# Value products of a causal attention made for two query tiles at a time, every second step

**Trace summary.** The page is one execution under the profiler, slowest core; times in us unless marked ns, Lnnn a source line. Parts: engine busy times, 40 slices in busy tenths (PEclk is TensorE's granted clock), DMA queues, the critical chain, the costliest instruction groups (busy, mean ns, idle before and its releaser), DMA issues. The chain is left out here.

```text
span 1758.9 us, 36739 instructions
## 1 busy us (share of the span) xinstructions
PE 1485.0 (84%) x11896; PEld 1129.9 (64%) x11896; DVE 1070.8 (61%) x2084; ACT 886.3 (50%) x1922; POOL 721.0 (41%) x432
## 2 busy tenths in 40 slices
PE   4799999999999999999999999999558702857780
PEld 2577777777777777777777777777446402645550
DVE  5466676666766656666666666676559307458613
ACT  2466666666666666666666666666313201212210
POOL 2543344433445334453334543344221753122474
PEclk8799999999999999999999999999858856976755
DMA  6110000000000000000000000000160333012136
GB/s 233 52 34 17 16 16 16 22 27 16 16 16 16 33 16 16 16 16 33 16 16 16 16 33 16 16 16 16 25 169 12 59 49 81 1 44 60 45 37 152
DMA packets 73988, 67.28 MB, mean 38 GB/s; under 512 B 13536, under 2 KB 64736, under 8 KB 73696
## 3 DMA queue, kind: packets, MB, share of 16 engines
q1 hardware_dynamic: 64736, 58.96, 11.0%
q0 software_dynamic: 9216, 7.87, 3.2%
HBM read 29.85 MB, written 20.19 MB: 28 GB/s over the span
## 5 line engine op out<-in xcount | busy, mean ns | idle before, releaser
L613 ACT ACTIVATE probs<-S,negmax 128x640 f32<-128x640 f32 (+7 forms) x512 | 379.7, 742 | 348.0 <-DVE negmax L700 332.8
L700 DVE TENSOR_REDUCE negmax<-S 128x1 f32<-128x640 f32 (+7 forms) x512 | 386.2, 754 | 261.1 <-PE S L459 256.2
L752 POOL TENSOR_TENSOR KL<-KT,KH 64x1024 fp32r<-64x1024 f32 x132 | 324.4, 2457 | 107.6 <-ACT KH L572 92.4
L476 PE MATMUL TP<-ident,probs 128*128 128x128 f32 x2320 | 355.2, 280 | 9.1 <-ACT PT L589 8.4
L476 PEld LDWEIGHTS TP<-ident,probs 128*128 128x128 f32 x2320 | 256.6, 141 | 159.0 <-issue 144.7
L489 PE MATMUL O<-PT,V 128*64 128x128 f32 x4668 | 313.1, 279 | 0.0
L456 PE MATMUL S<-KH,Q 128*128 128x512 f32 (+3 forms) x768 | 302.0, 393 | 10.6 <-POOL KL L752 10.6
L745 POOL TENSOR_TENSOR Q<-QT,Q 64x1024 fp32r<-64x1024 f32 x66 | 156.6, 2373 | 360.2 <-ACT Q L572 338.1
L677 DVE COPY PT<-TP 128x512 f32<-128x512 f32 (+3 forms) x386 | 203.3, 555 | 152.2 <-PE TP L476 148.7
L489 PEld LDWEIGHTS O<-PT,V 128*64 128x64 f32 x4668 | 250.9, 137 | 20.5 <-issue 5.6
L456 PE MATMUL S<-KL,Q 128*128 128x512 f32 (+3 forms) x768 | 255.6, 345 | 0.0
(11 more groups left out here) (178 smaller groups left out, 1734.2 us busy)
## 6 DMA issues: line engine op xcount, KB each, us to landing
xb<-XT SPq DMA_DIRECT2D x32, 512.0 KB, 3.2
zbuf<-zero_tile SPq DMA_DIRECT2D x16, 528.0 KB, 5.2
z_f<-zbuf SPq DMA_DIRECT2D x16, 512.0 KB, 7.3
wqk<-wqk_in SPq DMA_DIRECT2D x32, 128.0 KB, 2.0
table<-xn_f SPq DMA_DIRECT2D x8, 512.0 KB, 4.0
wu<-wu_in SPq DMA_DIRECT2D x33, 64.0 KB, 2.7
X<-x_in SPq DMA_DIRECT2D x4, 512.0 KB, 5.8
keyrow_f<-keyrow_in SPq DMA_DIRECT2D x4, 512.0 KB, 6.0
```

Source lines behind the costliest of these rows:

```text
L476: last = nc.tensor.transpose(TP[n % 2][:, (k - a) * P:(k - a + 1) * P], probs[:, h, pi % 2, k * P:(k + 1) * P], ident[:, :])
L613: nc.scalar.activation(probs[:, h, i % 2, 0:w], S[h][:, 0:w], ACT.Exp, bias=negmax[:, i % 2, h:h + 1], accum_out=rowsum[:, u, i, h:h + 1]) ...
L700: nc.vector.tensor_reduce(out=negmax[:, i % 2, h:h + 1], in_=S[h][:, 0:(i + 1) * P], op=ALU.max, axis=AX.X, negate=True).then_inc(max_read ...
L752: nc.gpsimd.tensor_tensor(KL[rows, par, h, :], KT[OWN[h], :], KH[OWN[h], par, h, :].bitcast(F32), ALU.subtract).then_inc(k_split, 1)
```

**Timings so far.**

| | us |
|---|---|
| median of 3 runs (lowest, highest) | 1755.75 (1754.21, 1761.07) |
| profiled execution, its time | 1760.68 |
| profiled execution, its span | 1758.9 |
| TensorE busy in the span | 1485.0 (84%) |
| VectorE, ScalarE, GpSimd busy | 1070.8, 886.3, 721.0 |
| value products (L489), busy on TensorE | 313.1, 4668 records |
| transposes of probabilities (L476), busy on TensorE | 355.2, 2320 records |

**Computes.**

```python
x = x + attn_a(layernorm(x)); x = x + ffn(layernorm(x)); x = x + attn_b(layernorm(x)); x = x + ffn(layernorm(x))
# attn_a
q, k, v = (xn @ w).reshape(bs, n, 16, 64)            # q * 1/sqrt(64), k * 1/sqrt(64)
dot = jnp.where(causal, einsum('bqhd,bkhd->bhqk', q, k), -inf)
att = softmax(dot, axis=-1)
out = einsum('bhqk,bkhd->bqhd', att, v).reshape(bs, n, h * hd)
return out @ w_u + b_u
```

**Modification.**

`PT` gets four buffers instead of two, indexed by the tile modulo 4. The value products of tiles `two` and `two + 1` (two even) are made together in the odd step i, with `two = (i - 3) % 8`: for the key tiles that both have, one product of 256 moving columns instead of two of 128; for the last key tile, one of 128. The even steps have no value products. `summed` counts blocks of two tiles, four in a pass (`SUMS`), and the waits for it are renumbered.

```diff
--- before.py
+++ after.py
@@ -246,7 +246,7 @@
         KL = sb("KL", [P, 2, 2, N], F32R)
         V = sb("V", [P, 2, BT, P])
         probs = sb("probs", [P, 2, 2, N])
-        PT = sb("PT", [P, 2, 2, N])
+        PT = sb("PT", [P, 2, 4, N])
         OT = sb("OT", [P, N])
         YT = sb("YT", [P, T])
         zero_tile = sb("zero_tile", [P, 2 * ZR * C // P // ZPARTS])
@@ -333,6 +333,8 @@
 
 
         ONE = 1
+        SUM0 = 2
+        SUMS = BT // 2
         EXP0 = 2
 
         def load_all(block):
@@ -357,7 +359,7 @@
                 nc.gpsimd.memset(V[:, 1, :, :], 0.0)
                 nc.gpsimd.memset(OT[:, :], 0.0)
                 nc.gpsimd.memset(zero_tile[:, :], 0.0)
-                nc.gpsimd.memset(PT[:, :, 0, :], 0.0)
+                nc.gpsimd.memset(PT[:, :, 2, :], 0.0)
                 nc.gpsimd.memset(rowsum[:, 1, :, :], 1.0)
 
                 for tile in (picks.row_of, picks.expert_of, picks.earlier):
@@ -432,7 +434,7 @@
         @block.tensor
         def _(pe):
             pe.sem_inc(run_turned, ONE)
-            pe.sem_inc(summed, ONE)
+            pe.sem_inc(summed, SUM0)
             pe.wait_ge(pair_loaded[0], 32)
             pe.wait_ge(cst_loaded, 32)
             for n, (kind, half, _) in enumerate(FIRST):
@@ -479,16 +481,27 @@
 
             def sum_values(j, u, i):
 
-                pi, pu = (i - 2) % BT, (u if i >= 2 else 1 - u)
+                two, pu = (i - 3) % BT, (u if i >= 2 else 1 - u)
                 pe.wait_ge(pt_dve, ONE + (2 * j + u) * EV_PAIR + ev_count(i - 2))
                 pe.wait_ge(pt_act, ONE + (2 * j + u) * EV_PAIR + ev_count(i - 2))
-                if pi % GT == 0:
-                    pe.wait_ge(o_copied, 2 * (2 * j + u) + 1 + pi // GT)
-                for k in range(pi + 1):
+                if two % GT == 0:
+                    pe.wait_ge(o_copied, 2 * (2 * j + u) + 1 + two // GT)
+                at = two % GT * P
+
+                def product(h, k, a, b, start, stop):
+                    cols = slice(at + a * P, at + b * P)
+                    return nc.tensor.matmul(O[OWN[h], cols].rearrange("p (t c) -> p t c", c=P),
+                                            V[:, pu, k, h * HD:(h + 1) * HD],
+                                            PT[:, h, two % 4 + a:two % 4 + b, k * P:(k + 1) * P], start=start, stop=stop)
+
+                if two == 0:
+                    pieces = [(0, 0, 1, True, True), (0, 1, 2, True, False), (1, 1, 2, False, True)]
+                else:
+                    pieces = [(k, 0, 2, k == 0, False) for k in range(two)]
+                    pieces += [(two + 1, 1, 2, False, False), (two, 0, 2, False, True)]
+                for piece in pieces:
                     for h in range(2):
-                        last = nc.tensor.matmul(O[OWN[h], (pi % GT) * P:(pi % GT + 1) * P],
-                                                V[:, pu, k, h * HD:(h + 1) * HD], PT[:, h, pi % 2, k * P:(k + 1) * P],
-                                                start=(k == 0), stop=(k == pi))
+                        last = product(h, *piece)
                 last.then_inc(summed, 1)
 
             def turn_rinv(pair, half):
@@ -520,14 +533,14 @@
                         scores(j, u, i, 1)
                         if i == 2:
                             turn_rinv(2 * j + u, 1)
-                        sum_values(j, u, i)
+                        if i % 2:
+                            sum_values(j, u, i)
                         turn(j, u, i, 1)
 
             J = NP // 2
             for h in range(2):
                 turn(J, 0, 0, h)
-            for i in (0, 1):
-                sum_values(J, 0, i)
+            sum_values(J, 0, 1)
             for half in range(2):
                 turn_rinv(NP, half)
             pe.wait_ge(wu_loaded[1], 16 * (J + 1))
@@ -585,14 +598,14 @@
                 for r, (a, b) in enumerate(blocks_of(pi)):
                     act.wait_ge(run_turned, ONE + before + m + r + 1)
                     if r == 0:
-                        act.wait_ge(summed, ONE + 2 * BT * j + BT * u + i)
-                    nc.scalar.activation(PT[:, 1, pi % 2, a * P:b * P], TP[(m + r) % 2][:, 0:(b - a) * P],
+                        act.wait_ge(summed, SUM0 + SUMS * (2 * j + u) + (i // 2 if i % 2 else i // 2 - 1))
+                    nc.scalar.activation(PT[:, 1, pi % 4, a * P:b * P], TP[(m + r) % 2][:, 0:(b - a) * P],
                                          ACT.Copy).then_inc(pt_act, 1)
 
             def copy_output(j, u, i):
 
                 pi = (i - 2) % BT
-                act.wait_ge(summed, ONE + 2 * BT * j + BT * u + i + 1)
+                act.wait_ge(summed, SUM0 + SUMS * (2 * j + u) + i // 2 + 1)
                 if i == 5:
                     act.wait_ge(proj_ready, len(FIRST) + (2 * j + u) * BT + 6)
                 nc.scalar.activation(OT[:, (pi // GT) * GC:(pi // GT + 1) * GC], O[:, :], ACT.Copy)\
@@ -673,8 +686,8 @@
                 for r, (a, b) in enumerate(blocks_of(pi)):
                     dve.wait_ge(run_turned, ONE + before + r + 1)
                     if r == 0:
-                        dve.wait_ge(summed, ONE + 2 * BT * j + BT * u + i)
-                    nc.vector.tensor_copy(PT[:, 0, pi % 2, a * P:b * P], TP[r % 2][:, 0:(b - a) * P])\
+                        dve.wait_ge(summed, SUM0 + SUMS * (2 * j + u) + (i // 2 if i % 2 else i // 2 - 1))
+                    nc.vector.tensor_copy(PT[:, 0, pi % 4, a * P:b * P], TP[r % 2][:, 0:(b - a) * P])\
                         .then_inc(pt_dve, 1)
 
             def scale_output(pair, half):
```

**Outcome.** Change in run time: +1.9%.

The changed kernel took 1791.43 us (median of 4 runs, 1790.05 to 1792.79), the kernel before 1758.13 us beside it (4 runs, 1754.21 to 1761.07). The ratio is 1.0191, 95% interval 1.0165 to 1.0216: slower by about 33 us. The profiled execution took 1790.05 us, its span is 1788.2 us.

A forecast was written before the change was run, and what follows sets the result against it. TensorE's work plus its waits was taken to bound the first attention. Waits of 1.5 us a pass against 0.3 saved gave 38 us over 32 passes, taken as 30: 1785 us, range 1738 to 1812.

The forecast's parts named there:

- The stage lasts as long as TensorE's own work plus its waits: First attention, 60 to 1248 us: TensorE is busy 1178.92 of 1188 us, so its work plus waits sets the length.
- Fewer and wider products stream the same columns, and there is no gap for them to fill: Value products, first attention: same columns, 0.055 us per 128-column record; TensorE already streams without a gap.
- Four fixed parts of a block go, but longer edges give most back, 0.3 us saved a pass: Value blocks: four of eight fixed parts of 0.2 us go; longer edges leave 0.3 us saved instead of 0.8.
- Waits of 1.5 us a pass: TensorE's added waits: 0.55 us from steps 3 and 4, 0.45 from step 6, 0.4 in step 0, 0.1 in step 2.
- The sum: First attention: 1.5 us of waits against 0.3 saved, 1.2 x 32 = 38 us, taken as 30 since some may be hidden.
- The way to faster, all fixed parts saved and nobody waits, 1730 us: First attention: other engines keep up, 0.8 x 32 = 26 us saved, 1730 us; chance 0.24 of faster by over 0.5%.

**Why the prediction was right.**

The forecast was 1785 us (1738 to 1812), slower; measured were 1791.43. The main cause is the one it named: in the even steps the value products had filled the time in which VectorE and ScalarE made maxima, exponentials and evictions, and taken out of there they leave TensorE waiting, while the odd steps grow by all that was moved: about 2 us of waits a pass against 1 us saved. With the new schedule alone, and every product 128 columns wide as before, the kernel took 1794.23 us, so the schedule costs and not the wide products. With each eviction of the transposes cut to 128 columns in both kernels (short evictions), which shortens the work behind those waits, the two stood at 1730.13 (changed) and 1734.72 us (before). Point by point, where a block is the value products of one step:

- **The stage lasts as long as TensorE's own work plus its waits.** It held: a pass takes 36.93 us before and 37.89 now, 31 us in 32 passes; outside the passes the two profiled executions differ by about 1 us. But TensorE's busy share, 1178.92 of 1188 us, made the kernel before look freer of waits than it is: with short evictions it gained 25 us too. By the distances between starts its transposes came 0.39, 0.17 and 0.14 us late in steps 5, 6 and 0; the idle figures show 0.23 of the first and nothing of the other two, because a matmul's duration contains its latency. The Trainium skill, Perfetto Trace Analysis, Identifying the Most-Contended Engine, says that the busy share of matmuls is no good measure of how close TensorE is to its roofline, because they are pipelined. The trace agrees that this share misleads, by those 25 us against 9 us that are not busy.
- **Fewer and wider products stream the same columns, and there is no gap for them to fill.** Right, and measured: 44 records of 128 columns take 2.55 us, the 24 that replace them 2.53. The Trainium skill, Perfetto Trace Analysis, Matmuls, holds larger matmuls to be more efficient than smaller ones where they are possible; from 128 to 256 columns, with two heads overlapping, this measurement shows next to none of that.
- **Four fixed parts of a block go, but longer edges give most back, 0.3 us saved a pass.** This term was mis-sized. The blocks of a pass take 9.07 us before and 8.39 now (sum of the means, start to next start), 0.68 us less: 0.61 are four fixed parts of 0.15, as the kernel with the new schedule and narrow products takes 8.47, and 0.07 came with the wide form; no longer edges took anything back. The way from scores to transposes is also shorter without a block between them, 0.07 us against 0.16, which makes it about 1.0.
- **Waits of 1.5 us a pass.** Also too small: with 1.0 saved and 0.96 lost in the sum they are about 2 us. Step 7's transposes are 0.72 us later than they were (1.67 behind the projection, not 0.95), where 0.45 was forecast. For steps 4 and 5 0.55 was forecast for the eviction; it is 0.35, and with it came a wait that wasn't in the sum, of step 5's scores for step 4's exponential, 0.44 (from 0.41 to 0.85 us between the transposes' start and the scores'). Step 3's transposes wait 0.28, not 0.1. Step 0 has about the forecast 0.4: the transposes start 0.42 us behind the mask that ends the scores, not 0.07, and take 0.16 longer. These come to 2.3 us. The forecast also left out that steps 6 and 0 would give back their old waits of 0.17 and 0.14.
- **The sum.** 1.2 us a pass was forecast, 0.96 is measured, because the saving was put 0.7 too low and the waits 0.5 too low, and the two errors largely cancel. The sum gave 38 us and was taken down to 30 with no row for it; the medians are 33 us apart. The direction and the place were what was understood; the size was in part luck.
- **The way to faster, all fixed parts saved and nobody waits, 1730 us.** The saving in it is real. The pair of kernels with short evictions shows what it is worth with fewer waits in the way: 5 us by the medians, not resolved from zero, and 0.22 us a pass in the traces (35.95 against 36.17), since 0.44 us of waiting for the exponential and 0.30 in front of step 7's transposes stay.

The wait can be read as a chain of fixed length. From the mask that ends step 3's scores to step 5's first transposes it is 7.36 us in the kernel before, 7.50 in the changed one, and 7.48 with the wide products spread over seven steps, though TensorE has 20, 12 and 12 records of value products to make in it. With short evictions, which shorten the chain itself, it is 6.96 (before) and 6.77 (changed). Taking work out of such a stretch gives nothing; putting it in the next one, where TensorE sets the pace, costs its full length: the block of step 5 grew by 0.64 us with the columns of 12 records more to stream, where 12 records at 0.055 us are 0.66.

**What to carry to other kernels.**

An engine that is busy all the time may still be paced by a chain of others in some stretches, and its work there is free: before moving work, measure for each stretch how far the released engine can come forward until the last result of the chain lands, and price the move by that and not by the engine's busy share. Spread such filler over all steps in proportion to what the other engines need there; batching it to save instructions is only worth what the fixed part of a batch costs, here 0.15 us a block and 0.09 us on the way to it. Read waits behind pipelined matmuls from start to start, since the idle figure leaves out what the modelled latency covers.

**What the runs showed of the hardware.**

- Two heads' float32 products on the two halves of the output partitions run at 0.055 us a record of 128 columns, and the width makes next to no difference: 60 records of 128 columns last 3.50 us, the 32 that replace them, most of 256, 3.46. The loads of the weights (137 ns each in both kernels) are hidden behind 128 columns as behind 256.
- A block of such products costs 0.15 us beyond its records (4 records take 0.37 us to the next start, 32 take 1.90), and from the last matmul of the scores to a block it is 0.16 us, start to start, where to transposes it is 0.07.
- A wait of 0.14 or 0.17 us in front of a matmul left no idle time in the profile, and one of 0.39 us left 0.23.
- Cutting the evictions of the transposes to 128 columns took 61 us off the changed kernel and 25 off the kernel before, which by its profile waited for evictions for 5.5 us in 900.
